# Spreading a scatter's transfers over more half steps of a scan loop, and an earlier release for some GpSimd products

**Profiler page.** The page is one execution under the profiler, slowest core; times in us unless marked ns, Lnnn a source line. Parts: engine busy times, 40 slices in busy tenths (PEclk is TensorE's granted clock), DMA queues, the critical chain, the costliest instruction groups (busy, mean ns, idle before and its releaser), DMA issues. The chain is left out here.

```text
span 1355.2 us, 19799 instructions
## 1 busy us (share of the span) xinstructions
PE 1150.4 (85%) x5740; PEld 870.6 (64%) x5740; DVE 1279.4 (94%) x1665; ACT 984.0 (73%) x1810; POOL 967.3 (71%) x511
## 2 busy tenths in 40 slices
PE   2927999799997988799888989799888989898875
PEld 2604666466655766677767767677766777676764
DVE  7599999999999999999999999999999998999993
ACT  1526566365664788898798888998898898987871
POOL 0204788989984558787787877777778777787885
PEclk9858999899998999999899989999899999899999
DMA  9794546667554567677776677668676676767751
GB/s 336 300 409 166 165 160 197 231 208 205 185 193 163 189 200 204 204 217 211 208 224 192 213 205 230 187 207 214 205 236 194 199 205 207 227 191 213 210 195 16
DMA packets 124506, 281.91 MB, mean 208 GB/s; under 512 B 16928, under 2 KB 66224, under 8 KB 124272
## 3 DMA queue, kind: packets, MB, share of 16 engines
q1 hardware_dynamic: 94240, 231.63, 52.1%
q0 software_dynamic: 29296, 45.88, 14.4%
q10 hardware_dynamic: 864, 3.15, 0.6%
HBM read 222.69 MB, written 61.57 MB: 210 GB/s over the span
## 5 line engine op out<-in xcount | busy, mean ns | idle before, releaser
L1105 POOL TENSOR_TENSOR scanbuf<-scanbuf,spreadbuf 128x1024 f32<-128x1024 f32 x255 | 637.2, 2499 | 251.9 <-DVE y L1179 246.0
L1189 DVE TENSOR_TENSOR_SCAN scanbuf<-scanbuf,state,y 128x512 f32<-128x512 f32 x384 | 468.5, 1259 | 0.0
L879 ACT ACTIVATE scanbuf<-region,am 128x512 f32<-128x512 f32 x512 | 340.2, 715 | 108.8 <-DVE scanbuf L1189 62.4
L1179 DVE TENSOR_TENSOR y<-region,spreadbuf 128x512 f32<-128x512 f32 x512 | 370.9, 767 | 0.0
L688 PE MATMUL y<-ident,scanbuf 128*128 128x128 f32 x2048 | 279.2, 281 | 65.3 <-POOL scanbuf L1105 64.6
L688 PEld LDWEIGHTS y<-ident,scanbuf 128*128 128x128 f32 x2048 | 241.0, 145 | 115.3 <-POOL scanbuf L1105 90.5
L644 PE MATMUL fh<-moebuf,wp 128*128 128x256 f32 x992 | 256.8, 405 | 31.2 <-ACT moebuf L891 29.2
L1116 POOL DMA_INDIRECT out<-moebuf,iy x124 | 226.6, 1827 | 40.9 <-issue 12.4
L644 PEld LDWEIGHTS fh<-moebuf,wp 128*128 128x128 f32 x992 | 193.6, 202 | 84.5 <-ACT moebuf L891 40.1
L1189 DVE TENSOR_TENSOR_SCAN scanbuf<-scanbuf,y 128x512 f32<-128x512 f32 x128 | 148.5, 1199 | 0.3 <-ACT scanbuf L879 0.3
L1095 POOL DMA_INDIRECT slot_inputs<-moebuf,slot x96 | 112.6, 1173 | 22.5 <-issue 22.2
(11 more groups left out here) (143 smaller groups left out, 1434.1 us busy)
## 6 DMA issues: line engine op xcount, KB each, us to landing
spreadbuf<-bc_rows SPq DMA_DIRECT2D x256, 512.0 KB, 4.7
wp<-in_packs SPq DMA_DIRECT2D x62, 514.0 KB, 5.5
moebuf<-slot_inputs SPq DMA_DIRECT2D x62, 258.0 KB, 5.3
wp<-in_packs SPq DMA_DIRECT2D x62, 257.0 KB, 5.0
slot_inputs<-gatedbuf POOLq DMA_DIRECT2D x17, 903.0 KB, 22.8
region<-in_x SPq DMA_DIRECT2D x4, 1024.0 KB, 9.4
xn_rows<-region SPq DMA_DIRECT2D x8, 512.0 KB, 5.2
xa<-in_x SPq DMA_DIRECT2D x8, 512.0 KB, 6.6
```

Of the source, the lines that this page charges most:

```text
L879: e = sa.activation(dA[q % DAR][:, i, :], delta[:, d, :], ACT.Exp, scale=am[:, at:at + 1])
L1105: gp.tensor_tensor(hC[q % 3], h[q % 3], Cb[k % 2], ALU.mult).then_inc(s_hC, 1)
L1179: dv.tensor_tensor(dBu[i][:, :], du[:, d, :], Bb[k % 2][:, i, :], ALU.mult).then_inc(s_dBu, 1)
L1189: dv.tensor_tensor_scan(h[q % 3][:, i, :], dA[q % DAR][:, i, :], dBu[i][:, :], 0.0 if first else state[:, at:at + 1], ALU.mult, ALU.add).t ...
```

**Timings so far.**

- time, median of 3: 1359.74 us (1357.48 to 1359.84)
- profiled execution: time, span: 1357.19 us, 1355.2 us
- VectorE busy: 1279.4 us (94%)
- GpSimd busy: 967.3 us (71%)
- TensorE, ScalarE busy: 1150.4 us (85%), 984.0 us (73%)
- product (L1105), 255: 637.2 us busy, 2499 ns each; idle before 251.9 us, most of it for VectorE's drive (L1179)
- drive (L1179), 512: 370.9 us busy, 767 ns each
- scatter transfer (L1095), 96: 112.6 us busy, 1173 ns each
- output transfer (L1116), 124: 226.6 us busy, 1827 ns each
- GpSimd busy in 200 to 400 us: 35.7 to 36.2 us of every 40
- GpSimd busy in 800 to 1000 us: 154.2 us of 200

**Reference program.**

```python
def _L0_attn_ref(x, W_in, ...):                      # x: (2, 2048, 256), already normalised
    x_, res = jnp.split(x @ W_in, [512], axis=-1)
    x_conv = _silu(causal depthwise conv of 4 taps over x_ + conv_b)
    delta, Bm, Cm = jnp.split(x_conv @ W_x, [64, 80], axis=-1)
    delta = softplus(delta @ W_dt + b_dt)
    deltaA = exp(delta * A)                          # 16 states for each of 512 channels
    dBu = delta * Bm * u
    state = dA_t * state + dBu_t                     # scan over the tokens
    y_t = sum over the 16 states of state * C_t
    return ((y + u * D) * silu(res)) @ W_out

def _L0_ffn_ref(x, ...):                             # 15 experts, the best 3 for each token
    topk_w, topk_idx = jax.lax.top_k(softmax(xt @ gate_w.T), 3)
    ...                                              # GEGLU of the chosen experts, weighted
    return y + ys                                    # ys: a shared expert on every token

x = x + _L0_attn_ref(xn, ...) + _L0_ffn_ref(xn, ...)
```

**Change tried.** The 96 transfers go out over half steps 4 to 60 instead of 8 to 55: one in each, and a second one in the 39 half steps in which VectorE has the most operations beside drives and scans (`side_jobs` counts them). The reload of the staging tiles and the numbering of rows follow the new places. A product whose half step has no scatter transfer, no output transfer and no adding of rows (`quiet`) waits for the first drive of the next half step instead of the second.

```diff
-        SCATTER = 8
-        def scatter_at(s):
-            u, half = divmod(s - SCATTER, 2)
-            return (u // (4 * TOPK), u % (4 * TOPK) // 4, u % 4, half) if 0 <= u < 8 * TOPK else None
+        UNITS = [(turn, k, j) for turn in range(2) for k in range(TOPK) for j in range(4)]
+        SPREAD = range(4, 61)
+
+        def side_jobs(q):
+            r, (turn, step) = q % 32, divmod(q - SHARED, SPERIOD)
+            n = {3: 1, 4: 1, 5: 2, 6: 2, 7: 1, 8: 1, 25: 1, 26: 1, 27: 2, 28: 2, 29: 1, 30: 1}.get(r, 0)
+            n += 2 * (10 <= r < 16) + (r in (16, 17)) + (r in (0, 1) and q >= 32)
+            return n + {0: turn > 0, 3: 1, 4: 2, 5: 1, 7: 1}.get(step, 0)
+
+        fullest = sorted(SPREAD, key=lambda q: -side_jobs(q))[:len(UNITS) * NT - len(SPREAD)]
+        blocks = [(q, n) for q in SPREAD for n in range(1 + (q in fullest))]
+        spread_at = {q: [(*UNITS[i // NT], i % NT) for i, (p, _) in enumerate(blocks) if p == q] for q in SPREAD}
+        unit_begins = {blocks[i * NT][0]: u for i, u in enumerate(UNITS)}
+        unit_ends = {blocks[i * NT + NT - 1][0]: u for i, u in enumerate(UNITS)}
...
-                unit = scatter_at(s - 4)
-                if unit is not None and unit[0] == 0 and unit[1] == TOPK - 1 and unit[3] == 0:
-                    load_stage(4 + unit[2])
+                if s - 2 in unit_ends and unit_ends[s - 2][:2] == (0, TOPK - 1):
+                    load_stage(4 + unit_ends[s - 2][2])
...
-                unit = scatter_at(s + 1)
-                if unit is not None and unit[3] == 0:
-                    number_rows(*unit[:3])
+                if s + 1 in unit_begins:
+                    number_rows(*unit_begins[s + 1])
...
-            def spread(turn, k, j, half):
+            def spread(turn, k, j, t):
...
-                for t in (2 * half, 2 * half + 1):
-                    gp.indirect_dma_start(x_slots[:, :],
-                                          bass.IndirectOffsetOnAxis(slot[:, lo + t:lo + t + 1], 0),
-                                          stage[j][:, t, :], None).then_inc(s_sc[j], 16)
+                gp.indirect_dma_start(x_slots[:, :], bass.IndirectOffsetOnAxis(slot[:, lo + t:lo + t + 1], 0),
+                                      stage[j][:, t, :], None).then_inc(s_sc[j], 16)
...
-                gp.wait_ge(s_dBu, 2 * q + 4)
+                quiet = q not in spread_at and q not in scatters and mamba_rows_at(q) is None
+                gp.wait_ge(s_dBu, 2 * q + 4 - quiet)
                 gp.tensor_tensor(hC[q % 3], h[q % 3], Cb[k % 2], ALU.mult).then_inc(s_hC, 1)
...
-                if scatter_at(q) is not None:
-                    spread(*scatter_at(q))
+                for block in spread_at.get(q, ()):
+                    spread(*block)
```

More of the change, by code:

```diff
@@ L1087, in spread @@
                 unit = turn * (4 * TOPK) + k * 4 + j
-                if half == 0:
+                if t == 0:
                     if unit == 0:
```

**Effect.** Change in run time: -0.38%.

| | before | after |
|---|---|---|
| time, median (11 executions each) | 1358.75 us (1355.28 to 1360.64) | 1353.33 us (1347.13 to 1359.26) |
| ratio, 95% interval | | 0.9962 (0.9946 to 0.9978) |
| the same in a second comparison (29 and 12 executions) | 1359.69 us | 1356.51 us, ratio 0.9982 (0.9964 to 1.0000) |
| span of the profiled execution | 1355.2 us | 1351.4 us |
| VectorE busy | 1279.4 us | 1272.7 us |

The change is faster by 5.4 us in the first comparison and by 3.2 us by the medians of the second, where the interval reaches 1.0000; forecast were 16.7 us (1343 us).

What follows compares the result with a forecast made beforehand. The prediction took VectorE to bound the kernel in the scan loop. From 1360 us it took off 14 us for spreading the transfers and 3 us for the early release, giving 1343 us, range 1328 to 1361.

Steps and rivals of the forecast that it cites:

- the 14 us: Half steps 4 to 60: spreading the transfers was to bring back some 14 of an estimated 24 us of VectorE lengthening.
- That VectorE sets the pace: Scan loop: VectorE is nearly always busy, so the time moves when its own instructions get longer or shorter.
- the 4.8 us that were forecast: Scatter stretch: a half step without lengthened operations would be about 4.8 us, less than GpSimd's 5.06.
- That a late product lengthens VectorE's two-input operations: Scatter stretch: GpSimd's product beside operations reading two SBUF tiles lengthens them; the drives lost 17 us, all operations 24 us.
- the average of GpSimd's load: Half steps 4 to 60: 39 with two transfers and 18 with one give GpSimd 4.66 us on average, under 4.8.
- The early release, about 3 us: Roughly 70 products released at the first drive: gain semaphore time and clear their tail from VectorE, about 3 us in all.
- the way to 1366 us: Early products: one starting beside the second drive lengthens it by 0.3 us or more, 21 us in all; slower 0.17.

**Why the forecast had the direction and missed the size.**

The forecast was 1343 us, 16.7 us less than before: 14 us from spreading the scatter's transfers and 3 us from letting some products start at the first drive. Measured were 1353.33 against 1358.75 us, ratio 0.9962 (0.9946 to 0.9978), and 0.9982 (0.9964 to 1.0000) in a second comparison. The stated range, 1328 to 1361 us, holds that by its width: two steps behind the 14 us failed, that freed VectorE time is saved time, and that the new placing frees 14 us of it. In what follows a half step is one turn of the scan loop: on VectorE two drives (the two-input products `dBu`), two scans and what side operations fall into it; on GpSimd one product, and in the scatter one or two transfers behind it.

**The main cause.** Spreading the transfers made VectorE's instructions shorter by 6.7 us in the half steps 4 to 60 (busy time 290.3 to 283.6 us), but these half steps became only 1.7 us shorter (299.25 to 297.57 us). The other 5.0 us came back as VectorE's waits, 3.6 us more for TensorE's matmuls of the shared expert and 2.7 us more for ScalarE's softplus, less 1.3 us elsewhere. With all 96 transfers left out, VectorE's busy time fell by 22.2 us and the stretch by only 6.7 us: so 7 to 8 us was about all that any placing of the transfers could bring there (7.8 us is what the stretch lost with 57 of them left, one per half step; one trace each), and 14 us were forecast. With ScalarE's Gelus of the shared expert made Identity and their table loads left out, the same change brought 4.1 instead of 1.7 us in these half steps. The rest of what the traces place is the early release: 1.4 us in half steps 61 to 74 and 0.3 us in the first four.

**That VectorE sets the pace**, so that the time moves with the length of its instructions, was read from its being nearly always busy (94%) and held only in part. This is the step that failed first, since it caps the gain whatever the placing. Part of that busy time was VectorE being held up beside GpSimd's products, and where it was, it was often not late: in half steps 51 to 54 of the kernel before two pairs of drives took 2.81 us instead of 1.29 us, and the shared expert's product then found its data ready. With the change these pairs took 2.12 and 1.54 us, and it waited 2.25 us for TensorE; with no transfer at all it waited 3.10 us. The four half steps took 21.24 us before, 21.13 us after, and 21.13 us with no transfer. TensorE was busy 19.4 to 19.5 us of them in every case. An instruction lengthened by contention counts as busy and hides the next engine's limit. For the same reason a half step without lengthening was not the 4.8 us that were forecast: with no transfer at all the half steps 4 to 60 took 292.55 / 57 = 5.13 us each, of which VectorE was busy 4.70.

**That a late product lengthens VectorE's two-input operations** was right. With one transfer per half step instead of one or two, a drive fell from 777 to 703 ns, and what VectorE's operations with SBUF inputs took above their undisturbed length fell from 18.8 to 3.7 us in half steps 4 to 60 (25.3 us in the kernel before). The Trainium skill says in "SBUF — State Buffer", section "SBUF: two separate sides", that the port pair which VectorE and GpSimd share is an exclusive lock: of a VectorE operation with two SBUF inputs and a GpSimd operation that reads SBUF, the one that starts first holds it for its whole length, and the other blocks. The trace agrees. The pair of drives begun at 265.60 us, beside a product of the kernel before that ran from 264.31 to 266.67 us, ended at 267.83 us, 1.16 us behind the product, where an undisturbed pair takes 1.29 us.

**That the average of GpSimd's load, 4.66 us per half step, would fall under VectorE's 4.8 us and so end most of the lag** was the second step that failed: 14 of 24 us of lengthening were to go, and 6.5 of 25.3 us went. The margin of the mean was nothing to speak of: VectorE's own work was 4.70 us per half step. And a pair of transfers with its product takes 5.06 us in the half step where it is. With one transfer per half step, VectorE's own work in the 39 half steps that got a pair was under 5.06 us in 24 of them. (A pair goes out behind a product that starts one half step later than the one whose side operations were counted; counted where it runs, it is 27 of 39.) Only 33 half steps have two or more side operations, so six pairs went to half steps with a single one, and half steps 4 to 18 still have pairs without a break. The new end cost most: up to the start of half step 59 the changed kernel had gained 3.1 us since half step 4, and half steps 59 and 60, which had no transfers near them before, took 1.4 us of it back. Two subtractions that took 0.79 us each there before were held to 1.51 us by products behind pairs. No run placed the same 96 transfers otherwise, so how much a better placing would give is not shown. Before:

```profile
408.99 0.79 DVE L1222 TENSOR_TENSOR region<-region 128x512 f32<-128x512 f32 x1
...
413.87 0.79 DVE L1226 TENSOR_TENSOR region<-region 128x512 f32<-128x512 f32 x1
```

After:

```profile
404.15 2.36 POOL L1116 TENSOR_TENSOR scanbuf<-scanbuf,spreadbuf 128x1024 f32<-128x1024 f32 x1
405.56 1.51 DVE L1233 TENSOR_TENSOR region<-region 128x512 f32<-128x512 f32 x1
...
409.75 2.37 POOL L1116 TENSOR_TENSOR scanbuf<-scanbuf,spreadbuf 128x1024 f32<-128x1024 f32 x1
411.16 1.51 DVE L1237 TENSOR_TENSOR region<-region 128x512 f32<-128x512 f32 x1
```

**The early release, about 3 us**, was right in its mechanism and too large in its sum: some 1.6 us show in the traces with the release alone. A product released at the first drive is recorded 0.3 us longer but ends 0.3 us sooner after the scans begin, and the second drive beside it stays at 0.69 us; so the way to 1366 us, a lengthened second drive, did not come about. On the timeline of the changed kernel (half step 65) the product starts 0.34 us ahead of the scans and ends 2.30 us after their start; before it ended 2.59 us after it:

```profile
432.00 1.29 DVE L1190 TENSOR_TENSOR y<-region,spreadbuf 128x512 f32<-128x512 f32 x2
432.87 2.64 POOL L1116 TENSOR_TENSOR scanbuf<-scanbuf,spreadbuf 128x1024 f32<-128x1024 f32 x1 [1.51 <-DVE y L1190]
433.21 2.44 DVE L1200 TENSOR_TENSOR_SCAN scanbuf<-scanbuf,state,y 128x512 f32<-128x512 f32 x2
```

With the release alone, half steps 61 to 74 took 63.28 us instead of 64.56. The first four took 16.9 us instead of 17.4, of which about 0.3 us is the release and the rest goes with a granted clock of 0.69 instead of 0.68. The 55 early products behind half step 74, three quarters of them, brought nothing that can be seen: that part took 844.4 to 846.5 us with them, and 844.2 to 846.1 us without. The traces show why: 42 of the 55 end no sooner behind the second drive than before (less than 0.2 us), and each of these starts 0.5 to 0.6 us before the end of a GpSimd transfer, most often an output transfer. Of the 13 that end sooner, 12 start at most 0.1 us before the end of the transfer ahead of them. In half step 81 the second drive begins at 512.19 us before and at 508.91 us after, and the product ends 3.93 us later in both:

```profile
511.87 1.85 POOL L1116 DMA_INDIRECT out<-moebuf,iy  x1 [0.17 <-issue]
...
513.14 2.98 POOL L1105 TENSOR_TENSOR scanbuf<-scanbuf,spreadbuf 128x1024 f32<-128x1024 f32 x1
```

```profile
508.60 1.85 POOL L1127 DMA_INDIRECT out<-moebuf,iy  x1 [0.17 <-issue]
...
509.89 2.95 POOL L1116 TENSOR_TENSOR scanbuf<-scanbuf,spreadbuf 128x1024 f32<-128x1024 f32 x1
```

**What stays open.** The two traces of the whole change place 3.4 and 3.8 us of the gain, all of it ahead of half step 75; both intervals of the whole change hold that. Single traces vary, though: one of the spreading alone gained only 1.0 us in half steps 4 to 60, and its first four took 18.6 us at a granted clock of 0.63. In the time, neither part alone gained anything that can be seen (0.9993, 0.9975 to 1.0010, for the spreading; 1.0007, 0.9991 to 1.0023, for the release). The 1.6 us that the release alone shows in the traces would be 0.9988, outside that interval. So that the kernel's gain is the sum of the two is likely from the stretches and not shown by the times, and whether the two do a little more together was not settled.

**What to carry to other kernels.**

Before pricing the end of a contention, ask what the held-up engine would do with the time: look at the next instruction that takes another engine's data and at how long ahead of it that data was ready; leaving the contending work out once gives roughly the ceiling. Balance per step, not on average: on the timeline a step with more of the second engine's work than the first engine has time for delays the next ones, even if the mean fits. An early release helps only where it is the last thing waited for. And compare stretches between two fixed instructions: here those of some 60 and 300 us mostly repeated to about 0.2 us, and once to 0.7 us, where whole executions differed by 10.

**What the runs showed of the hardware.**

GpSimd's product, started while VectorE's second two-input drive was running, did not slow the drive (0.69 us with and without) and lost nothing: it was recorded with 2.64 instead of 2.34 us and ended 0.3 us sooner. VectorE's two-input operations behind a running product were held for up to 1.5 us a pair of drives (2.81 against 1.29 us), while scans beside the product kept their 2.44 us a pair. TensorE's granted clock in half steps 4 to 60 was 0.97 before and 0.98 after, so nearly always its upper level, 2.4 GHz, and 1.00 in half steps 51 to 54. The kernel before has one short stretch at the lower level more (0.66 granted in 245 to 250 us), where VectorE was busy 5.00 of 5.00 us; 1.3 us of the gain were there already by half step 28, ahead of it. In the first four half steps the clock does show: without the early release they took 17.4 us at 0.68 and 18.6 us at 0.63, and TensorE's eight matmuls of the shared expert took 4.46 and 5.71 us there.
